# One-hots of the degree count laid out with the edge index innermost in 16 bits, and a turn moved ahead of the router product

**Trace summary.** How to read it: one execution, slowest core, us unless ns; L and a number is a source line. 1 busy time by engine, 2 the same in 40 slices (tenths; PEclk the granted TensorE clock), 3 DMA queues, 4 the chain that set the end, 5 groups by cost and what they waited for, 6 DMA issues and landing times. The chain is left out here.

```text
span 3389.2 us, 49956 instructions
## 1 busy us (share of the span) xinstructions
PE 2564.8 (76%) x12770; PEld 2114.8 (62%) x12770; DVE 1933.0 (57%) x6044; ACT 1278.6 (38%) x4608; POOL 1804.5 (53%) x1887
## 2 busy tenths in 40 slices
PE   5998767667676665589999788888888798747078
PEld 4887656656665555366667566666666676637067
DVE  7971388888888887466544533333333333356345
ACT  1331245555555454333233333333333333354023
POOL 0007677777777775121000377777777777250545
PEclk9995688888878888688888756666656656755589
DMA  7345644444444445620000233333333333310443
GB/s 200 98 118 132 190 108 113 112 111 113 112 113 112 111 111 152 218 69 16 25 25 1 73 106 106 106 105 105 106 106 105 106 105 106 113 59 1 115 139 88
DMA packets 263655, 348.46 MB, mean 103 GB/s; under 512 B 153545, under 2 KB 193599, under 8 KB 262119
## 3 DMA queue, kind: packets, MB, share of 16 engines
q0 software_dynamic: 87936, 235.05, 24.4%
q1 hardware_dynamic: 175446, 110.32, 12.5%
HBM read 288.25 MB, written 61.20 MB: 103 GB/s over the span
## 5 line engine op out<-in xcount | busy, mean ns | idle before, releaser
L1380 POOL DMA_INDIRECT Gb<-normed_rows,SRCT x784 | 741.2, 945 | 595.0 <-SPq L1372 356.5
L1401 PE MATMUL pAb<-HOTb,Gb 128*128 128x128 f32 x3136 | 839.3, 423 | 153.6 <-DMA Gb<-normed_rows,SRCT 123.5
L1401 PEld LDWEIGHTS pAb<-HOTb,Gb 128*128 128x128 f32 x3136 | 655.7, 295 | 337.3 <-DMA Gb<-normed_rows,SRCT 278.7
L1441 DVE TENSOR_TENSOR ACC<-ACC,pAb 128x256 f32 x784 | 330.7, 422 | 641.7 <-PE pAb L1401 568.9
L978 POOL DMA_INDIRECT GX<-ft_rows,SRCT x432 | 411.9, 954 | 131.5 <-issue 130.2
L1060 ACT ACTIVATE ACC<-apA 128x254 f32 x784 | 300.5, 383 | 419.9 <-PE apA L1133 344.6
L1133 PE MATMUL apA<-AHOT,GX 128*128 128x129 f32 x1920 | 303.1, 328 | 85.6 <-DVE GX L1282 85.2
L1133 PEld LDWEIGHTS apA<-AHOT,GX 128*128 128x128 f32 x1920 | 288.9, 240 | 103.6 <-DVE GX L1282 103.5
L1420 ACT ACTIVATE HOTb<-OFFb 128x1024 f32<-128x1024 f32 x98 | 103.6, 1057 | 603.3 <-PE pAb L1401 603.2
L978 POOL DMA_INDIRECT G<-ft_rows,SRCT x288 | 275.3, 956 | 87.6 <-issue 86.8
L1416 ACT ACTIVATE OFFb<-iota,NRELb 128x128 f32<-128x128 f32 x784 | 239.7, 388 | 7.6 <-issue 1.0
(11 more groups left out here) (381 smaller groups left out, 4514.9 us busy)
## 6 DMA issues: line engine op xcount, KB each, us to landing
ebuf<-in_edge_attr_dram SPq DMA_DIRECT2D x49, 448.0 KB
Gb<-normed_rows,SRCT POOLq DMA_INDIRECT x784, 2.7
rows_by_expert<-ffn_PADT SPq DMA_DIRECT2D x1, 10360.0 KB
sT<-rows_by_expert SPq DMA_DIRECT2D x80, 129.5 KB, 2.1
GX<-ft_rows,SRCT POOLq DMA_INDIRECT x480
sums_by_rank<-rrowa SPq DMA_DIRECT2D x49, 128.0 KB, 1.7
sums_by_rank<-rrowb SPq DMA_DIRECT2D x49, 128.0 KB, 1.7
GX<-in_x_dram SPq DMA_DIRECT2D x11, 560.0 KB
```

The lines of the kernel that those rows point to most:

```text
L1380: pool.indirect_dma_start(G[g % R][m][:, :], None, TABLE[:, :], bass.IndirectOffsetOnAxis(ap=SRCT[:, t:t + 1], axis=0)).then_inc(g_in[g % ...
L1401: last = nc.tensor.matmul(pA[b][:, o:o + EP], G[k][m][:, c * 128:(c + 1) * 128], HOT[k % 2][:, m, :], start=True, stop=True)
L1441: last = nc.vector.tensor_tensor(acc[:, :, ds(b, EP)], acc[:, :, ds(b, EP)], pA[q][:, o:o + KD * EP].rearrange("p (c r) -> p c r", c=KD), ...
```

**Old kernel.**

- time, median of 3 runs: 3390.11 us (3381.62 to 3392.85)
- profiled execution: 3391.1 us, span 3389.2 us
- busy share of the span: PE 76%, PEld 62%, DVE 57%, ACT 38%, POOL 53%
- mean granted clock of TensorE: 0.737 of full speed
- degree loop: from about 32 us to 237 us
- router loop: about 3029 us to 3142 us

**Reference program.**

```python
x = x + _L0_gnn_ref(_layernorm(x), edge_attr_64, src, dst, ...)   # edge softmax attention, 100000 edges
x = x + _L0_ffn_ref(_layernorm(x)[None], ...)[0]                  # gated experts
x = x + _L1_gnn_ref(_layernorm(x), src, dst, W_src, gamma, beta)  # mean over incoming edges, batch norm, relu
x = x + _L1_ffn_ref(_layernorm(x)[None], router_w, router_b, ...)[0]

# in _L1_gnn_ref: how many edges end in each node
deg = jax.ops.segment_sum(jnp.ones((msgs.shape[0],), dtype=features.dtype), dst, num_segments=n)
...
x = (x - mean) * jax.lax.rsqrt(var + BN_EPS) * gamma + beta
return jax.nn.relu(x)

# in _L1_ffn_ref: one expert of 32 for each row
logits = xf @ router_w.T + router_b
idx = jnp.argmax(logits, axis=-1)
```

**Modification.** The one-hot tiles get the edge index as the innermost of their two free dimensions; the iota (as a 125 x 16 table, each value written 16 times) and the two digit arrays are copied to bf16 once, into a buffer that is free until then, and DVE compares those. PE now reads every 16th element of the tiles, both as weights and as moving data. In the router loop PE issues `turnz(g + 1)` before `logits(g - 1)`, and ACT runs `relu` three groups ahead of `copy` where it ran two ahead.

```diff
@@ -318,13 +318,15 @@
 
         HS = 4
         FB = F[:, :].bitcast(bf16)
-        hotA = [FB[:, k * C * P:(k + 1) * C * P].rearrange("p (c a) -> p c a", a=P) for k in range(HS)]
-        hotB = [FB[:, HS * C * P + k * C * NT:HS * C * P + (k + 1) * C * NT].rearrange("p (c b) -> p c b", b=NT)
+        hotA = [FB[:, k * C * P:(k + 1) * C * P].rearrange("p (a c) -> p a c", c=C) for k in range(HS)]
+        hotB = [FB[:, HS * C * P + k * C * NT:HS * C * P + (k + 1) * C * NT].rearrange("p (b c) -> p b c", c=C)
                 for k in range(HS)]
         QI = sb(s, "QI", [QB, NQ, EP], i32)
         QF = sb(s, "QF", [QB, NQ, EP])
         DA = sb(s, "DA", [EP, ES])
         DB = sb(s, "DB", [EP, ES])
+        IOTAC = CONTU[:, 0:P * C].rearrange("p (a c) -> p a c", c=C)
+        DAH, DBH = (CONTU[:, P * C + k * ES:P * C + (k + 1) * ES] for k in range(2))
         XNB = sb(s, "xn", [128, 2 * GT * D])
         XNT = sb(s, "xnT", [128, 2 * GT * KD * P])
         xn = [XNB[0:P, k * GT * D:(k + 1) * GT * D].rearrange("p (m d) -> p m d", d=D) for k in range(2)]
@@ -536,7 +538,7 @@
                 def count(c):
                     pe.wait_ge(hot, c + 1)
                     for m in range(C):
-                        last = nc.tensor.matmul(pH[0:NT, 0:P], hotB[c % HS][:, m, :], hotA[c % HS][:, m, :],
+                        last = nc.tensor.matmul(pH[0:NT, 0:P], hotB[c % HS][:, :, m], hotA[c % HS][:, :, m],
                                                 start=False, stop=False, skip_group_check=True)
                     last.then_inc(hot_used, 1)
 
@@ -677,6 +679,7 @@
                 nc.vector.memset(QI[:, NQ - 1, :], 0)
                 dve.drain()
                 dve.sem_inc(idx_set, 1)
+                nc.vector.tensor_copy(IOTAC, iota[:, 0:P].unsqueeze(2).to_broadcast([EP, P, C]))
                 nc.vector.memset(VB[:, :], 0.0)
                 nc.vector.memset(ZB[:, :], 0.0).then_inc(zb_ready, 1)
                 nc.vector.memset(NEXQ[:, :], -1.0)
@@ -686,9 +689,9 @@
                 def onehots(c):
                     if c >= HS:
                         dve.wait_ge(hot_used, c - HS + 1)
-                    for to, a, w in ((hotA, DA, P), (hotB, DB, NT)):
-                        last = nc.vector.tensor_tensor(to[c % HS], iota[:, 0:w].unsqueeze(1).to_broadcast([EP, C, w]),
-                                                       a[:, c * C:(c + 1) * C].unsqueeze(2).to_broadcast([EP, C, w]),
+                    for to, a, w in ((hotA, DAH, P), (hotB, DBH, NT)):
+                        last = nc.vector.tensor_tensor(to[c % HS], IOTAC[:, 0:w, :],
+                                                       a[:, c * C:(c + 1) * C].unsqueeze(1).to_broadcast([EP, w, C]),
                                                        ALU.is_equal)
                     last.then_inc(hot, 1)
 
@@ -727,6 +730,9 @@
                 nc.vector.tensor_scalar(DA[:, :], DB[:, :], 12582912.0, None, ALU.subtract)
                 dve.drain()
                 nc.vector.scalar_tensor_tensor(DB[:, :], DA[:, :], -float(NT), DX[:, 1:ES + 1], ALU.mult, ALU.add)
+                nc.vector.tensor_copy(DAH, DA[:, :])
+                dve.drain()
+                nc.vector.tensor_copy(DBH, DB[:, :])
                 dve.drain()
                 stats(0)
                 onehots(0)
@@ -2186,12 +2192,12 @@
                     nc.scalar.activation(SD[:, o], MV[:, o, 1], ACT.Sqrt, bias=epsc[0:P, :]).then_inc(sd_ready, 1)
 
                 late = 8
-                relu(0)
-                relu(1)
+                for g in range(3):
+                    relu(g)
                 for g in range(NGR):
                     copy(g)
-                    if g + 2 < NGR:
-                        relu(g + 2)
+                    if g + 3 < NGR:
+                        relu(g + 3)
                     if g and g % CH == 0:
                         roots(g // CH - 1)
                     if g >= late:
@@ -2244,10 +2250,10 @@
 
                 turnz(0)
                 for g in range(NGR + 1):
+                    if g + 1 < NGR:
+                        turnz(g + 1)
                     if g:
                         logits(g - 1)
-                    if g + 1 < NGR:
-                        turnz(g + 1)
                     if g < NGR:
                         turn(g)
```

**Outcome.** Run time went up by 5.8%.

The changed kernel takes 3584.75 us (median of 8 runs, 3578.8 to 3588.05); the kernel before, run beside it, 3388.64 us. The ratio is 1.0575 with a 95% interval of 1.0562 to 1.0588: 196 us slower. The profiled execution spans 3586.3 us against 3389.2.

The account below looks back on a forecast made before the run. The prediction took TensorE to hold the degree loop, with the positions and last stage waiting for the router loop's end. It summed 3390 - 7 - 14 = 3369, took 3372 us as savings may land in other waits, range 3360 to 3412.

Parts of the forecast that it names:

- What held the loop: Degree loop: TensorE holds it with VectorE close behind, busy 48.09 and 48.30 of 50 us from 150 to 200 us.
- the 75 us of saving: Degree loop: the two compares on VectorE take about half their 2233 and 983 ns, freeing some 75 us over 49 chunks.
- What TensorE gets back: Degree loop: TensorE regains only its idle time, 1.9 us in 50, so 7 us over the loop's 205 us.
- the term for TensorE's reads: Degree loop: the 3369 us sum contains no cost for TensorE reading every 16th element in the 784 products.
- the rival that it named: Degree loop: TensorE reads every 16th element at half rate, 36 us more, ending at about 3410 us; nearly even odds.
- 20 us of waiting gone: Router loop: the turn fills TensorE's 1.07 us wait for the copy of turned rows, saving about 0.85 us 24 times.
- 6 given back at the choice of experts: Router loop: ten instructions of some 0.5 us in every fifth group, hidden less well by a shorter period, cost about 6 us.
- the 0.85 us forecast: Router loop: a turn of 0.85 us with its inputs ready takes about that much off each 4.4 us period.

**Why the prediction was wrong.**

The main cause: TensorE had to read every 16th bf16 element of the one-hot tiles, which raised a product of the degree count from 64 to 237 ns. There are 784 of them on the engine that holds the loop, and the granted clock fell with them, from 0.93 to 0.59, which slowed TensorE's other work in the loop. Together this delayed the degrees by 214 us; the reordered router loop won some 21 us back, and the whole kernel took 3584.75 us for 3388.64. With the 50-wide weights put back to dense columns and only the 125-wide moving data left with their step the kernel still took 3579.86 us; with a step of 2 elements and everything else as in the change it took 3358.13 us.

What held the loop. The prediction said that TensorE holds the degree loop and VectorE is close behind. That was right, and it is the reason why the change could only win little there. VectorE's compares fell from 157.5 to 86.5 us, close to the 75 us of saving that were forecast.

What TensorE gets back. The forecast was 7 us, its idle time. It could not show in the change itself; with the step of 2 elements the first gather behind the degrees starts some 10 us sooner than with the router loop's reordering alone (232.8 us against 242.9). That the size is near is partly luck: TensorE's waits fell by only 4 us, and 7 us came from unchanged work at a higher granted clock (0.98 for 0.94), which the forecast did not have.

The step that failed is the term for TensorE's reads. The forecast took TensorE's products as unchanged, at no cost for reading every 16th element; the rival that it named had 36 us, from half rate: 58 ns to about 105 ns a product. Nothing in the profile before showed this operand, and half rate was a guess that set the top of the range. The rival's own sum was small as well: twice 58 ns is 116, which makes 45 us and an end near 3422 us. Measured were 237 ns. The extra 2.77 us of a chunk of 16, times 49, are 136 us.

What was missing altogether is the clock. In the loop after, the granted clock is about 0.6 where it was 0.93, and of TensorE's unchanged work the 16 score matmuls of a period take 3.37 us for 1.78. In one period 5.5 of the 9.75 us lost are the products' own and 4.2 the other work's. Added up from start to start over the whole loop, the unchanged work (transposes, score matmuls, projection) took 226 us for 136, so some 91 us went this way. With the 136 us of the products' own, less the 15.5 us that TensorE had waited for the turned edge features in the loop before and did not wait in this one, that makes 212 of the 214 us. The clock goes with the slow products from run to run. From 50 to 230 us it stood at 0.94 with dense tiles, at 0.61 with the step of 16 in both; with dense moving data and a step of 16 in the weights alone at 0.82, with a step of 4 in both at 0.87, with a step of 2 at 0.98. But it does not explain the products. Here 16 of them run at granted clock 1.00, and the four transposes behind them have their full speed (0.41 us, as before the change):

```profile
47.18 3.40 PEld L541 LDWEIGHTS pH<-F 128*50 128x50 bf16 x16 [0.17 <-issue]
...
50.97 0.41 PEld L550 LDWEIGHTS pT<-ident,xn 125*128 125x128 f32 x4 [0.39 <-issue]
```

They take 3.79 us (47.18 to 50.97). At the lower level 16 of them take 3.78 us. The two stretches (first the times, then the busy time of PE, PEld, VectorE, ScalarE and GpSimd, then the granted clock):

```profile
47.18:50.97 3.79, 3.79 (x18) 2.66 (x17) 0.00 (x0) 1.96 (x7) 0.00 (x0) 1.00 1.00 249
239.00:242.78 3.78, 3.78 (x17) 2.65 (x16) 0.00 (x0) 0.59 (x1) 0.00 (x0) 0.50 0.00 0
```

The Trainium skill, SBUF — State Buffer, section "Door 1: The DMA port swizzle", says that SBUF, the on-chip memory that holds these tiles, has lines of 16 bytes, that at least two accesses to a line are needed for full bandwidth, and that one can step by up to 8 bf16 elements for free. The trace agrees on the 16 bytes: 234 to 237 ns as soon as no two elements share them. It differs on the rest: a step of 8 costs the full price, and with two elements in a line a product still takes 121 ns for 64; the measurement decides. For VectorE the Trainium skill, VectorE: DVE Perf Modes, section "What auto-detection actually checks", wants every tensor in 16 bits and with a step of one element for the double rate; the trace agrees, 2233 ns to 1196 ns.

The router loop. The forecast was 20 us of waiting gone and 6 given back at the choice of experts, 14 in all. With that part alone the kernel took 3371.18 us, ratio 0.9949 (0.9935 to 0.9963), 16 to 17 us less, and the positions that the last stage waits for came 21.0 us sooner. The period fell from 4.4 to 3.45 us, near the 0.85 us forecast, and the longest wait behind the choice grew from 1.80 to 4.47 us. Added up from start to start, the shorter periods gave 22 us and the choice took back 8.5, so 13.5 are left: this mechanism held. The other 7 us were not forecast. The first six periods ran mostly at granted clock 1.00 and five of them took 2.20 us each; at 0.50, where the clock stood for the rest of the loop and for the whole of it in the kernel before, a period takes the 3.45 us. What raised the clock there is not shown; every run with the reordered loop has this stretch.

So the router loop's saving was placed and sized about right, the degree loop's only came out with a step of 2, and one term that no row priced outweighed both, with the clock that it took along. The range stopped at 3412 us, which was half rate, though no row bounded that cost.

**What to carry to other kernels.**

A layout that is dense for the engine that writes a tile is a layout with a step for the one that reads it; price both sides, and first that of the engine that holds the loop. Here an innermost run of two bf16 elements, a step of 4 bytes for TensorE, kept VectorE's double rate and TensorE's full speed, where a run of 16 made the degrees 214 us late. When the cost of an access has no row, let the range be as wide as the reader's share of the path makes it, and count what a lower granted clock does to all the other work of that engine.

**What the runs showed of the hardware.**

- Product of 50 weights by 125 moving bf16 elements, by the step of both operands: 64 ns dense, 66 at 2 elements, 121 at 4, 234 at 8, 237 at 16. That is about 1.9 ns for each 16 bytes of moving data that hold one or two of the elements.
- Moving data with a step of 16 alone: 232 ns; weights alone: 104 ns; both: 237 ns. The two reads seem to overlap, as the costs do not add.
- The slow product takes 3.79 us for 16 at a granted clock of 1.00 and 3.78 at 0.50: it does not follow TensorE's clock.
- From 150 to 200 us TensorE was busy 50.00 of 50 us both with the step of 16, at granted clock 0.59, and with the step of 2, at 1.00; a busy engine in the profile is not one that keeps its clock.
- VectorE's 16-bit compare runs at 1191 to 1197 ns for 2000 elements with an innermost run of 16, 8, 4 or 2 elements, against 2233 ns for float32 inputs.
